# Work around the start of a scan stage: bits fetched and rows split in the stage before, first step sizes and products made by halves

### What does this kernel compute?

```python
h = relu(layernorm(x)); x = x + L0(h, adj, h0, y)      # masked by labels, rows divided by their sum
h = relu(layernorm(x)); x = x + L1(h, adj, ...)        # graph convolution, then a Mamba scan
h = relu(layernorm(x)); x = x + L2(h, adj, ...)        # hyperbolic layer
h = relu(layernorm(x)); x = x + L3(h, dist=adj, ...)

def mamba(h, ...):                                     # inside L1; L = nodes, 256 channels, 16 states
    xc, z = split(h @ w_in)
    u  = silu(causal_conv(xc))
    dt = softplus((u @ w_xp)[:, :8] @ w_dt + b_dt)
    B, C = (u @ w_xp)[:, 8:24], (u @ w_xp)[:, 24:]
    hst = exp(dt * A) * hst + dt * B * u               # for each node in order
    return ((hst @ C) + u * D_skip) * silu(z) @ w_out

def artanh(x):                                         # inside L2
    return 0.5 * (log1p(x) - log1p(-x))
```

### What does the change do?

Five things are done together. The bits of block 0 get a buffer that is alive in both stages, and their four transfers are issued by SyncE at the end of the masked stage, once the stores of `adj_compact` have landed. VectorE splits the first two groups of rows at the end of its masked program instead of in the scan stage. For the first chunk alone, SiLU of the convolved input, the logarithm of the softplus, the step size, the product with the input, and the product with B of the first state are made for each half of 128 channels by itself, each half signalled alone, and the first decay is computed earlier in ScalarE's order. The matmuls that aggregate block 1 get an order of their own (`FIRST_FILL`). The series of the two `artanh` are computed before the wait for the logarithms.

```diff
 def layernorm_last(nc, ctx, m):
+        dve.sem_inc(high_ready, EARLY)          # EARLY = 2
+        dve.sem_inc(halves_ready, EARLY)
...
-        split(0)
+        split(EARLY)
...
-        for g in range(1, T // GT):
+        for g in range(EARLY + 1, T // GT):
...
 def aggregate_masked(...):   # sync
+            for k in range(RING):
+                sp.wait_ge(bits_out[k], 16 * (NCH // RING + 1))
+            for k in range(4):
+                sp.dma_start(first_bits[:, k, :].bitcast(BF16),
+                             m.adj8[0, :, k * QT * W // 2:(k + 1) * QT * W // 2]).then_inc(first_bits_in[k], 16)
...
                              # vector
+            dve.wait_ge(n_done, NB - 1)
+            dve.wait_ge(masked_used, NB * NPAIR + 4)
+            for g in range(EARLY):
+                at = slice(g * GT, (g + 1) * GT)
+                dve.tensor_copy(m.hh[:, at, 0:D], m.agg[:, at, :]).then_inc(split_step, 1)
+                dve.wait_ge(split_step, 2 * g + 1)
+                dve.tensor_tensor(m.hh[:, at, D:2 * D], m.agg[:, at, :], m.hh[:, at, 0:D], ALU.subtract).then_inc(split_step, 1)
+            dve.wait_ge(split_step, 2 * EARLY)
...
 def hyperbolic_chain(...):
+        artanh_series(norm[:, OF_X])            # square, eight steps of the polynomial
         dve.wait_ge(for_dve, 6)
         artanh(norm[:, OF_X], S("at_x"))
...
+        artanh_series(S("n_h"))
         dve.wait_ge(for_dve, 11)
         artanh(S("n_h"), S("at_h"))
...
 def mamba(...):              # gpsimd
+            def first_step_size():
+                for h in range(2):
+                    pool.wait_ge(first_ln, h + 1)
+                    pool.tensor_tensor(dts[:, 0, h, :], dts[:, 0, h, :], soft[:, h, :], ALU.add).then_inc(first_dt, 1)
+                    pool.wait_ge(first_dt, 2 * h + 1)
+                    pool.tensor_tensor(dtu[:, h, :], dts[:, 0, h, :], us[:, 0, h, :], ALU.mult).then_inc(first_dt, 1)
+                pool.wait_ge(first_dt, 4)
+                pool.sem_inc(dt_ready, 2)
+                pool.wait_ge(bbc_in[0], 16)
+                for h in range(2):
+                    pool.tensor_tensor(bx[:, 0, h, :], dtu[:, h, :], bbc[:, 0, 0, :], ALU.mult).then_inc(first_dt, 1)
+                pool.wait_ge(first_dt, 6)
+                pool.sem_inc(bx_ready, 1)
...
                              # scalar, first chunk alone
                 if u == 16:
                     take_u(f, q, 0)
+                    if first:
+                        first_half_silu()
                 if u == 19:
                     take_u(f, q, 1)
-                    silus(f, q)
+                    if first:
+                        second_half_silu()
...
+                if isinstance(f, int) and f == 0:
+                    act.wait_ge(soft_step, 2 * h + 2)
+                    act.activation(soft[:, h, :], soft[:, h, :], ACT.Ln, bias=1.0).then_inc(first_ln, 1)
...
                              # vector, first state
+                    if isinstance(c, int) and c == 0 and n == 0:
+                        dve.wait_ge(first_dt, 5 + h)
                     dve.tensor_tensor_scan(...)
...
                              # tensor
             FILL = (2, 18, 8, 4, 0, 0, 0, 6, 2, 4, 8, 4, 12, 8, 4, 0)
+            FIRST_FILL = (2, 18, 8, 4, 0, 4, 0, 6, 12, 4, 8, 4, 4, 4, 2, 0)
```

More of the change, by code:

```diff
@@ L252, in _, with aggregate_masked @@
             on_scalar(act)
-def aggregate_masked(nc, m, a, x_in):
+def aggregate_masked(nc, m, a, x_in, first_bits, first_bits_in):
     KC = CH * W
@@ L281, in aggregate_masked @@
         n_rstd, n_shift, n_eps = sb("n_rstd", [P, BT], FP32), sb("n_shift", [P, BT], FP32), sb("n_eps", [P, 1], FP32)
-        n_step, n_root, n_made = sem("n_step"), sem("n_root"), sem("n_made")
+        n_step, n_root, n_made, n_done = sem("n_step"), sem("n_root"), sem("n_made"), sem("n_done")
+        split_step = sem("split_step")
         h0_in, r_step, x_step = sem("h0_in"), sem("r_step"), sem("x_step")
@@ L342, in normalise_step @@
                     for t in range(BT):
-                        act.activation(m.agg[:, bass.ds(ib * BT + (t - BT), 1), :].rearrange("p a d -> p (a d)"), at(t), ACT.Relu,
-                                       scale=n_rstd[:, t:t + 1], bias=n_shift[:, t:t + 1])
+                        last = act.activation(m.agg[:, bass.ds(ib * BT + (t - BT), 1), :].rearrange("p a d -> p (a d)"), at(t), ACT.Relu,
+                                              scale=n_rstd[:, t:t + 1], bias=n_shift[:, t:t + 1])
+                    last.then_inc(n_done, 1)
             def body(ib, back):
@@ L588, in hand, with artanh_series @@
             dve.wait_ge(for_act, n)
-        def artanh(n, out):
-            tt(out, S("lp"), S("lm"), ALU.subtract)
+        def artanh_series(n):
             tt(S("sq"), n, n, ALU.mult)
@@ L597, in artanh @@
             stt(S("poly"), S("poly"), 1.0, n, ALU.add, ALU.mult)
+        def artanh(n, out):
+            tt(out, S("lp"), S("lm"), ALU.subtract)
             stt(S("poly"), out, -0.5, S("poly"), ALU.mult, ALU.add)
@@ L927, in on_vector, with mamba @@
         dve.wait_ge(self.w_ready, 5)
-def mamba(nc, m, a, weights, tag, fused):
+EARLY = 2
+def mamba(nc, m, a, weights, tag, fused, bits=None, bits_in=None):
     with ExitStack() as ctx:
@@ L957, in mamba @@
         if fused:
-            bits = sb("bits", [P, 4, KQ], FP8)
             hs = m.agg[:, 0:LAG * 2 * BT, :].rearrange("p (r h t) d -> p r h (t d)", r=LAG, h=2)
@@ L975, in mamba @@
         b_ready, c_step, soft_step, dt_ready = sem("b_ready"), sem("c_step"), sem("soft_step"), sem("dt_ready")
+        first_silu, first_ln, first_dt = sem("first_silu"), sem("first_ln"), sem("first_dt")
         h_step, g_centred, g_squared, mx_ready, mx_squared, mx_out = sem("h_step"), sem("g_centred"), sem("g_squared"), sem("mx_ready"), sem("mx_squared"), sem("mx_out")
         b_out, bbc_in, cbc_in, pooled = sem("b_out"), [sem(f"bbc_in{k}") for k in range(4)], [sem(f"cbc_in{k}") for k in range(2)], sem("pooled")
-        bits_in, bits_used = [sem(f"bits_in{k}") for k in range(4)], sem("bits_used")
+        bits_used = sem("bits_used")
         if fused:
@@ L1069, in bits_load @@
                     return
-                if not (isinstance(g, int) and g == 0):
-                    sp.wait_ge(bits_used, g * 4 + (k - 3))
+                sp.wait_ge(bits_used, g * 4 + (k - 3))
                 src = m.adj8[g, :, :] if isinstance(g, int) else m.adj8[bass.ds(g, 1), :, :].rearrange("b p n -> (b p) n")
@@ L1098, in body @@
                         bits_load(c + 3, 3)
-            for g in range(2):
-                for k in range(4):
-                    bits_load(g, k)
+            for k in range(4):
+                bits_load(1, k)
             b_store(0, 0)
@@ L1183, in body @@
                 for n in range(ST):
-                    times_b(c, q, n)
+                    if not (isinstance(c, int) and c == 0 and n == 0):
+                        times_b(c, q, n)
                     if front and n == 6:
@@ L1196, in _ @@
             refine_root(0)
-            step_size(0, 0)
+            first_step_size()
             chunks(pool, body)
@@ L1258, in silu_z, with first_half_silu, second_half_silu @@
                 act.activation(zs[:, q, :, :], zs[:, q, :, :], ACT.Silu).then_inc(z_ready, 1)
+            def first_half_silu():
+                act.wait_ge(misc_free, use(0, U0) + 1)
+                act.preload_act_table_set("silu_and_others")
+                act.activation(us[:, 0, 0, :], us[:, 0, 0, :], ACT.Silu).then_inc(first_silu, 1)
+            def second_half_silu():
+                act.wait_ge(misc_free, use(0, U1) + 1)
+                act.activation(us[:, 0, 1, :], us[:, 0, 1, :], ACT.Silu).then_inc(first_silu, 1)
+                act.wait_ge(first_silu, 2)
+                act.sem_inc(u_ready, 1)
             def silus(f, q):
@@ L1262, in silus @@
                 act.activation(us[:, q, :, :], us[:, q, :, :], ACT.Silu).then_inc(u_ready, 1)
-                if not (isinstance(f, int) and f == 0):
-                    silu_z(f - 1, 1 - q)
+                silu_z(f - 1, 1 - q)
                 act.preload_act_table_set("natural_log_exp_and_others")
@@ L1283, in softplus @@
                 act.activation(soft[:, h, :], soft[:, h, :], ACT.Exp, scale=-1.0).then_inc(soft_step, 1)
-                if h == 1:
+                if isinstance(f, int) and f == 0:
+                    act.wait_ge(soft_step, 2 * h + 2)
+                    act.activation(soft[:, h, :], soft[:, h, :], ACT.Ln, bias=1.0).then_inc(first_ln, 1)
+                    if h == 1:
+                        act.wait_ge(first_ln, 2)
+                        act.sem_inc(soft_step, 1)
+                elif h == 1:
                     act.wait_ge(soft_step, 5 * f + 4)
@@ L1310, in front_step @@
                     take_h_t(f)
+                first = isinstance(f, int) and f == 0
                 if u == 16:
                     take_u(f, q, 0)
+                    if first:
```

(44 more changed lines are left out.)

### What did one profiled run look like?

How to read it: one execution, slowest core, us unless ns; L and a number is a source line. 1 busy time by engine, 2 the same in 40 slices (tenths; PEclk the granted TensorE clock), 3 DMA queues, 4 the chain that set the end, 5 groups by cost and what they waited for, 6 DMA issues and landing times. The chain is left out here.

```text
span 1389.3 us, 21821 instructions
## 1 busy us (share of the span) xinstructions
PE 1091.0 (79%) x7014; PEld 727.3 (52%) x7064; DVE 1061.9 (76%) x1399; ACT 831.5 (60%) x1583; POOL 629.7 (45%) x428
## 2 busy tenths in 40 slices
PE   0466677666677688999999999999978572699995
PEld 0233444333443334565665666566655562588884
DVE  7888898888898506999998989899897974633333
ACT  2766677666677135766776777676776632533333
POOL 3012112112112108998988989898897940000000
PEclk9998998998998899999999999999997785799998
DMA  9588898888897316435353443525322204255551
GB/s 277 212 308 313 338 341 307 307 321 312 336 338 266 129 51 227 131 107 173 96 169 114 147 134 111 173 78 175 106 78 93 76 16 161 61 165 164 166 166 35
DMA packets 66931, 252.84 MB, mean 182 GB/s; under 512 B 8392, under 2 KB 9168, under 8 KB 54032
## 3 DMA queue, kind: packets, MB, share of 16 engines
q1 hardware_dynamic: 49584, 220.56, 46.8%
q10 hardware_dynamic: 17280, 31.46, 6.0%
HBM read 219.88 MB, written 32.11 MB: 181 GB/s over the span
## 5 line engine op out<-in xcount | busy, mean ns | idle before, releaser
L1448 DVE TENSOR_TENSOR_SCAN agg<-ps,state_fast,bx_fast 128x512 f32<-128x512 f32 x320 | 391.5, 1266 | 73.9 <-ACT ps L1380 37.2
L1154 POOL TENSOR_TENSOR bx_fast<-dtu_fast,bbc_fast 128x1024 f32<-128x1024 f32 x160 | 374.0, 2367 | 24.2 <-DVE agg L1448 11.9
L1380 ACT ACTIVATE ps<-dts_fast,decay_fast 128x512 f32<-128x512 f32 x320 | 217.9, 686 | 104.1 <-DVE agg L1448 96.9
L400 DVE TENSOR_TENSOR masked<-bits,ps 128x1024 bf16<-128x1024 fp8e4 x200 | 235.6, 1218 | 24.1 <-DVE bits L391 20.4
L438 PE MATMUL ps<-h_halves,masked 128*128 128x257 f16 x1600 | 232.1, 292 | 11.0 <-DVE masked L400 10.3
L357 ACT ACTIVATE sign_out<-adj 128x2048 bf16<-128x2048 uint32 x100 | 190.2, 1902 | 37.3 <-DVE bits L391 30.3
L777 PE MATMUL ps<-h_halves,bits_l 128*128 128x257 f16 x1600 | 178.7, 275 | 33.5 <-DVE h_halves L668 33.5
L426 PE MATMUL ps<-y_block,yt 16*128 16x512 bf16 x400 | 82.5, 417 | 154.6 <-DVE masked L400 90.3
L1626 PE MATMUL ps<-bits_fast,h_halves 128*128 128x512 fp8e4 x800 | 194.3, 385 | 11.3 <-DMA bits_fast<-adj_compact 10.8
L438 PEld LDWEIGHTS ps<-h_halves,masked 128*128 128x128 bf16 x1600 | 148.3, 103 | 87.1 <-issue 42.7
L777 PEld LDWEIGHTS ps<-h_halves,bits_l 128*128 128x128 fp8e4 x1600 | 156.8, 98 | 55.4 <-DVE h_halves L668 33.8
(11 more groups left out here) (289 smaller groups left out, 1246.6 us busy)
## 6 DMA issues: line engine op xcount, KB each, us to landing
adj<-in_adj SPq DMA_DIRECT2D x100, 1024.0 KB, 6.8
bbc_fast<-b_rows SPq DMA_DIRECT2D x80, 512.0 KB, 4.4
adj_compact<-bits ACTq DMA_DIRECT2D x100, 256.0 KB, 5.3
bits_fast<-adj_compact SPq DMA_DIRECT2D x40, 640.0 KB, 4.5
bits_l<-adj_compact SPq DMA_DIRECT2D x40, 640.0 KB, 4.0
cbc_fast<-b_rows SPq DMA_DIRECT2D x40, 256.0 KB, 4.8
x_cur<-in_x SPq DMA_DIRECT2D x5, 512.0 KB, 5.8
h_block<-in_L_gnn_h SPq DMA_DIRECT2D x10, 256.0 KB, 5.2
```

The costliest lines, as they stand in the source:

```text
L400: dve.tensor_tensor(masked[:, q % 4, :, :], bits[:, r, j * 2 * W:(j + 1) * 2 * W].rearrange("p (s n) -> p s n", s=2), m.acc[2 + q % 2][:, ...
L1154: pool.tensor_tensor(bx[:, n % LAG, :, :], dtu[:, :, :], bbc[:, n // 2 % 4, n % 2, :].unsqueeze(1).to_broadcast([P, 2, W]), ALU.mult).then ...
L1380: act.activation(da[u % 3], dts[:, q, h, :], ACT.Exp, scale=decay[:, h * ST + n:h * ST + n + 1]).then_inc(a_ready, 1)
L1448: dve.tensor_tensor_scan(hs[:, n % LAG, h, :], da[u % 3], bx[:, n % LAG, h, :], state[:, u:u + 1], ALU.mult, ALU.add).then_inc(scan_done, 1)
```

### How long did it take before?

| | |
|---|---|
| time, median of 3 runs | 1390.66 us |
| the profiled execution's own time / its span | 1391.41 us / 1389.3 us |
| mean granted clock of TensorE | 0.927 |
| TensorE matmuls busy | 1091.0 us (79%) |
| VectorE busy | 1061.9 us (76%) |
| ScalarE busy | 831.5 us (60%) |
| GpSimd busy | 629.7 us (45%) |

### Faster or slower?

New time over old: 0.997, so close to no change.

The changed kernel takes 1386.8 us (median of 14 runs, 1385.7 to 1388.33); beside it the kernel before took 1390.63 us (14 runs). The ratio is 0.997 with a 95% interval of 0.9962 to 0.9978: 3.8 us faster by the medians, 3.1 to 5.3 us by the interval.

What follows compares the result with a forecast made beforehand. No engine was taken as full around the change; one dependent chain sets the order. The sum was 1390.7 - 4.3 + 0.3 - 2.8 - 0.9 = 1383.0 us, expected between 1380.6 and 1386.8.

Steps and rivals of the forecast that it cites:

- TensorE's first block would start 4.3 us earlier, less 0.3 us for splits that run beside GpSimd: Start of scan stage: early bits and splits let TensorE begin near 467.2, 4.3 us off; splits beside GpSimd charged 0.3 us.
- The second state's product 2.8 us earlier, by halves: First chunk of scan stage: working by halves brings the second state's product, which the scans follow, about 2.8 us earlier.
- The halved SiLU gains nothing: Before the first chunk's projection: no gain, since twelve moved matmuls fill the 2.44 us of idle time.
- The two series, 0.9 us: Hyperbolic stage: two series started before the logarithms each fill 0.45 us of waiting, 0.9 us together.
- TensorE's clock as the way to slower: First block's 80 matmuls, started earlier, at 0.385 instead of 0.236 us each: 12 us cost, 1395 us; chance of slower 0.03.

### Why the prediction had the direction and twice the size

The forecast was 1383.0 us, 7.7 us less than before. Measured were 3.8 us less, and 1386.8 us is the very edge of the stated range, 1380.6 to 1386.8: that it lies inside is luck, because the forecast put 0.3 us on the step that failed. One step of its sum failed, the first block's start with the price of the splits ahead of it. It accounts for 2.7 of the 3.9 us that are missing; what became of the other 1.2 us is open.

- **TensorE's first block would start 4.3 us earlier, less 0.3 us for splits that run beside GpSimd.** Here it failed. TensorE started 1.5 us earlier (470.01 for 471.53) and finished the block 1.3 us earlier. The bits were in time: their fetch was issued at 441.88, ahead of the last stores of other blocks' bits (the last at 457.07), because it waits only for those of block 0. But the splits did not fit into VectorE's 4.38 us of idle time, although their undisturbed lengths, 2 x (0.69 + 1.22) = 3.8 us, do. In that gap GpSimd makes the last three additions, and the two engines took turns: the second cast went from 0.69 to 1.75 us, the subtractions from 1.22 to 1.94 and 2.17 us, the additions from 1.04, 1.26 and 1.26 to 1.42, 2.24 and 1.52 us, and the scan stage began 2.9 us later. This is the main cause of the missing gain: 4.0 us forecast net, 1.3 us had. It is shown by the same operations made to run one behind the other, where all came back to 0.7, 1.22, 1.04 and 1.26 us and the kernel took 1389.07 us. Priced as if the two engines could not overlap at all, the splits would have left almost nothing of the gain: run one behind the other, TensorE started 8.88 us after the last step on the masked stage's row sums, and 9.03 us before the change. The changed kernel took 7.63 us, nearer to that than to the 5.0 us of the forecast (9.03 less 4.0).
- The Trainium skill states this exclusion as a rule: SBUF — State Buffer, section "Who interferes with whom", says that a VectorE operation with two SBUF inputs, or a cast in a two-port mode, and a GpSimd operation reading SBUF exclude one another, the second waiting until the first is done. This case's trace agrees: each operation ends 0.55 to 1.12 us after the other engine's.
- **What the early splits buy.** Little as placed. With the fetch early and no early split, TensorE started its first block 7.95 us after the last step on the row sums and ended it after 27.78 us; with two early splits it was 7.63 and 26.52 us, with one 6.12 and 25.39 us, and before the change 9.03 and 27.72 us. So two early splits were worth 0.3 us at the block's start and 1.3 us at its end, and 0.9 us of the latter go with a lower granted clock in the one trace without them; that kernel, with the early fetch, ended the block no earlier than the kernel before. The kernels took 1387.77, 1386.8 and 1386.05 us with none, two and one: the order is that of the block's end, but neighbours are not told apart by their intervals.
- **The second state's product 2.8 us earlier, by halves.** Right. In the traces the gain grew from 1.3 us at the end of the first block to 4.0 us at the second pair of scans, and with the first chunk made whole again, and its matmuls in the old order, the kernel took 1389.03 us, 2.2 us more than the changed one. The first scan alone gained 5.3 us, 4.0 more than the block, and 1.2 us of that were given back in a wait of the second state, as forecast.
- **The halved SiLU gains nothing.** Nearly: the projection gained 0.35 us more than the work ahead of it, behind the matmuls moved there.
- **The two series, 0.9 us.** Right by the trace: the stage began 4.66 us earlier and its aggregation 5.55 us earlier. No run took this part out alone.
- **TensorE's clock as the way to slower.** The feared 12 us, 80 matmuls at 0.385 us each, did not come. The first 4 us of the block ran at a granted clock of 0.64 before and 0.58 after, and the 80 matmuls took 18.7 and 18.9 us from first start to the next line; the forecast of an unchanged block was near enough. The price itself was read wrongly: 0.385 us is the mean length of one record, and records overlap. Where 70 matmuls went by in 14.89 us, 0.21 us each, their records are 0.379 us long. That the 12 us are near a possible price is chance: at a granted clock of 0.50 ten matmuls went by in 4 us, and by an estimate from that a block wholly at this level would cost some 13 us.

In the traces the long last aggregation starts 5.5 us earlier: 1.3 from the first block, 2.6 up to the third pair of scans (534.24 for 538.17), 0.7 in the ten chunks behind and 0.9 from the series. The 0.7 us I count to no part of the change: over all traces looked at, the time from the third pair of scans to the hyperbolic stage went from 624.7 to 627.4 us without a difference in that work. Without the 0.7 us the parts come to 4.8 us, inside the interval of the measured gain, 3.1 to 5.3 us. The medians, 3.8 us apart, are what the runs support.

### What carries over to other kernels?

Idle time of VectorE is free only against what GpSimd does in it: before moving a cast or a two-input operation there, look at GpSimd's row of the same stretch and add the two engines' times instead of taking the longer. Here 3.8 us of splits and 3.6 us of additions took 6.5 us together. Behind a barrier the later of both counts, so work put in front of one can take back most of what it was to save: here the barrier came 2.9 us later for 3.8 us of splits. The chain of whole-tile steps over two engines was shortened by halving it, and the gain to book was that of the second product, 2.7 us, not the 4.0 us of the first.

### What did the runs show of the hardware?

An operation of VectorE or GpSimd that is held by the other engine is drawn as a longer record and not as idle time: the second early cast is a record of 1.75 us, and of 0.69 us where it runs alone.

The aggregation of block 0 began at a low clock in every kernel looked at, with TensorE idle for 7.9 to 10.8 us ahead of it. How long it was idle does not order them: the granted clock of the first 4 us was 0.50 after 7.9 us and 0.64 after 10.8 us. The windows of the changed kernel, and of the one with the early fetch alone (stretch, length, busy time and count of each engine, granted clock, share of the transfers, GB/s):

```profile
470.01:474.01 4.00, 4.00 (x12) 1.46 (x12) 3.79 (x15) 1.36 (x3) 0.00 (x0) 0.58 0.02 4
474.01:488.90 14.89, 14.89 (x70) 6.84 (x69) 3.82 (x5) 1.65 (x4) 0.00 (x0) 1.00 0.45 132
```

```profile
471.16:475.16 4.00, 4.00 (x10) 1.50 (x11) 3.79 (x9) 1.65 (x4) 0.00 (x0) 0.50 0.00 0
475.16:490.99 15.83, 15.83 (x73) 7.10 (x71) 4.19 (x5) 0.00 (x0) 0.00 (x0) 0.96 0.43 124
```

At 0.50, the 1.2 GHz level, ten matmuls went through in 4 us, 0.40 us each; at 1.00, the 2.4 GHz level, they took 0.21 us each. The whole block took 18.7 to 18.9 us in the three kernels whose first 4 us had 0.58 to 0.64, and 19.3 to 19.9 us in the three with 0.50. So some 1 us of difference between two such kernels can be the clock alone. That may be why the kernel with the splits put behind the additions (19.9 us) came out 1.5 us above its expectation; no run shows it apart.
